# Merging the node rows: one product per group of five node tiles in SBUF instead of one per tile with PSUM scratch

## What was changed

In `merge_nodes` the coefficients are no longer written to a PSUM tile of their own but over `be` and `ga` in SBUF. The three operations on each tile (weight the sum, weight the own row into PSUM, add) become three on each group of five tiles, and the own rows' product lies in a new SBUF tile, `selfx`, for which there is one buffer. The own rows' product now comes first of the three. The semaphore `agg` counts groups instead of tiles, so TensorE waits for the group of a tile. Nothing else is changed.

```diff
         agg = sbuf(nc, tmp, nm + "agg", [T, NT, H, D])
+        selfx = sbuf(nc, tmp, nm + "selfx", [T, TG, H, D])
...
-        ps_c = psum(nc, tmp, nm + "ps_c")
-        ps_s = psum(nc, tmp, nm + "ps_s")
...
-                    coef(dve.tensor_tensor(ps_c[0:T, th(g)], flat(be, g), flat(den, g), ALU.mult))
-                    coef(dve.tensor_tensor(ps_c[0:T, NT * H + g * TG * H:NT * H + (g + 1) * TG * H], flat(ga, g), flat(den, g), ALU.mult))
+                    coef(dve.tensor_tensor(flat(be, g), flat(be, g), flat(den, g), ALU.mult))
+                    coef(dve.tensor_tensor(flat(ga, g), flat(ga, g), flat(den, g), ALU.mult))
...
                 for g in range(NT // TG):
                     coefficients(g)
-                    for t in range(g * TG, (g + 1) * TG):
-                        of = lambda first: ps_c[0:T, first + t * H:first + (t + 1) * H].unsqueeze(2).to_broadcast([T, H, D])
-                        own = ps_s[0:T, 0:H * D].rearrange("p (h f) -> p h f", f=D)
-                        weighted(dve.tensor_tensor(agg[:, t, :, :], one[:, t * H:(t + 1) * H, 0:D], of(0), ALU.mult))
-                        weighted(dve.tensor_tensor(own, lay.x_node[:, t, :].unsqueeze(1).to_broadcast([T, H, D]), of(NT * H), ALU.mult))
-                        dve.tensor_tensor(agg[:, t, :, :], agg[:, t, :, :], own, ALU.add).then_inc(s["agg"], 1)
+                    ag = agg[:].rearrange("p t h f -> p (t h) f")[:, th(g), :]
+                    ts = slice(g * TG, (g + 1) * TG)
+                    weighted(dve.tensor_tensor(selfx[:],
+                                               lay.x_node[:, ts, :].unsqueeze(2).to_broadcast([T, TG, H, D]),
+                                               ga[:, ts, :].unsqueeze(3).to_broadcast([T, TG, H, D]), ALU.mult))
+                    weighted(dve.tensor_tensor(ag, one[:, th(g), 0:D],
+                                               flat(be, g).unsqueeze(2).to_broadcast([T, TG * H, D]), ALU.mult))
+                    dve.tensor_tensor(ag, ag, selfx[:].rearrange("p t h f -> p (t h) f"), ALU.add).then_inc(s["agg"], 1)
                     if g:
                         leave(g - 1)
...
                 def turn(t):
-                    pe.wait_ge(s["agg"], t + 1)
+                    pe.wait_ge(s["agg"], t // TG + 1)
```

## What the kernel has to compute

```python
def gatv2_layer(x, src, dst, Wl, Wr, att, bias, n_nodes, heads):
    xl = (x @ Wl).reshape(N, heads, Dh)
    xr = (x @ Wr).reshape(N, heads, Dh)
    e = jax.nn.leaky_relu(xl[src] + xr[dst], NEG_SLOPE)
    logits = jnp.einsum('ehd,hd->eh', e, att)
    m = jax.ops.segment_max(logits, dst, num_segments=n_nodes)
    a = jnp.exp(logits - m[dst])
    denom = jax.ops.segment_sum(a, dst, num_segments=n_nodes)
    alpha = a / denom[dst]
    out = jax.ops.segment_sum(alpha[:, :, None] * xl[src], dst, num_segments=n_nodes)
    return out.mean(axis=1) + bias
```

## The kernel as it stood

| | before |
|---|---|
| time, median of 3 | 4089.57 us (4086.79 to 4091.06) |
| time of the profiled execution | 4089.57 us |
| its span | 4087.8 us |
| PE busy (TensorE matmul) | 3300.5 us, 81% |
| PEld busy (TensorE weight load) | 2212.1 us, 54% |
| DVE busy (VectorE) | 2805.8 us, 69% |
| ACT busy (ScalarE) | 1702.7 us, 42% |
| POOL busy (GpSimd) | 2877.9 us, 70% |
| mean granted TensorE clock | 0.898 |

### One profiled run, no edit

How to read it: one execution, slowest core, us unless ns; L and a number is a source line. 1 busy time by engine, 2 the same in 40 slices (tenths; PEclk the granted TensorE clock), 3 DMA queues, 4 the chain that set the end, 5 groups by cost and what they waited for, 6 DMA issues and landing times. The chain is left out here.

```text
span 4087.8 us, 76312 instructions
## 1 busy us (share of the span) xinstructions
PE 3300.5 (81%) x24219; PEld 2212.1 (54%) x24219; DVE 2805.8 (69%) x6824; ACT 1702.7 (42%) x3682; POOL 2877.9 (70%) x2229
## 2 busy tenths in 40 slices
PE   0499999999999999995259877777777778557886
PEld 0246666666666666674236555554555555346663
DVE  3558888888888888876628755555555566478872
ACT  3254444444444444422124433333333332156651
POOL 4488888887777777423778888888888883568860
PEclk9899999999999999977579988888888887589897
DMA  2233333333333333322124433333333332112220
GB/s 58 50 65 87 81 88 86 87 86 85 88 85 84 82 87 85 71 63 74 43 50 87 83 70 72 68 68 68 67 69 72 68 69 44 36 34 44 43 48 28
DMA packets 612701, 277.99 MB, mean 68 GB/s; under 512 B 450601, under 2 KB 572877, under 8 KB 611716
## 3 DMA queue, kind: packets, MB, share of 16 engines
q1 hardware_dynamic: 263920, 103.06, 11.5%
q0 software_dynamic: 110784, 80.17, 11.2%
q10 hardware_dynamic: 237600, 89.88, 9.0%
HBM read 164.01 MB, written 106.40 MB: 66 GB/s over the span
## 5 line engine op out<-in xcount | busy, mean ns | idle before, releaser
L900 PE MATMUL L_e_ps_z<-L_e_xT,L_w_abs 128*128 128x500 f32 x2700 | 1499.9, 642 | 0.0
L825 POOL DMA_INDIRECT L_e_xs<-in_x_dram,src_idx x880 | 1192.0, 1355 | 339.3 <-issue 261.0
L825 POOL DMA_INDIRECT L_e_xs<-x_d,src_idx x820 | 1077.5, 1314 | 253.3 <-issue 249.7
L951 PEld LDWEIGHTS L_e_ps_v<-L_e_xs,L_e_p 125*128 125x128 f32 x5400 | 856.4, 203 | 628.2 <-issue 571.9
L995 ACT ACTIVATE L_e_rl<-L_e_ps_z 128x500 f32<-128x500 f32 x1350 | 793.0, 587 | 880.8 <-PE L_e_ps_z L900 880.8
L951 PE MATMUL L_e_ps_v<-L_e_xs,L_e_p 125*128 125x65 f32 x5400 | 792.9, 273 | 12.1 <-DVE L_e_acc L1179 10.6
L1179 DVE SCALAR_TENSOR_TENSOR L_e_acc<-L_e_acc,L_e_row,L_e_ps_v 128x130 f32<-128x130 f32 (+1 forms) x1440 | 450.1, 313 | 423.3 <-PE L_e_ps_v L951 282.0
L887 PE MATMUL L_e_ps_x<-ident,L_e_xs 125*64 125x125 f32 x1800 | 289.0, 286 | 309.6 <-DMA L_e_xs<-x_d,src_idx 253.1
L988 ACT ACTIVATE L_e_xT<-L_e_ps_x 128x500 f32<-128x500 f32 x450 | 264.3, 587 | 620.2 <-PE L_e_ps_x L890 603.3
L900 PEld LDWEIGHTS L_e_ps_z<-L_e_xT,L_w_abs 128*128 128x128 f32 x2700 | 426.5, 197 | 78.1 <-issue 24.5
L1162 DVE TENSOR_TENSOR L_e_p<-L_e_ohc,L_e_ae 125x640 f32<-125x640 f32 x540 | 427.4, 819 | 0.2 <-PE L_e_ps_v L951 0.2
(11 more groups left out here) (304 smaller groups left out, 3654.2 us busy)
## 6 DMA issues: line engine op xcount, KB each, us to landing
L_v_d<-L_e_acc ACTq DMA_DIRECT2D x225, 260.0 KB, 3.0
L_e_dlb<-dloc_d SPq DMA_DIRECT2D x90, 468.8 KB
L_v_d<-L_e_acc ACTq DMA_DIRECT2D x225, 130.0 KB, 2.8
L_e_xw<-x_d SPq DMA_DIRECT2D x1800, 12.0 KB
L_e_xs<-in_x_dram,src_idx POOLq DMA_INDIRECT x900
L_e_xs<-x_d,src_idx POOLq DMA_INDIRECT x900
L_e_lim<-limits_d SPq DMA_DIRECT2D x180, 39.1 KB
g_xs<-x_d,src_idx POOLq DMA_INDIRECT x240, 3.0
```

What stands on the lines that cost most here:

```text
L825: pool.indirect_dma_start(xs[c.slot(XR)][:, n, 0:D], None, lay.x_rows, bass.IndirectOffsetOnAxis(k.src_idx[:, u:u + 1], 0)).then_inc(gath[ ...
L900: pe.matmul(ps_z[part % ZR][:, 0:QT], lay.w_abs[:, part * 128:(part + 1) * 128], xT[q][:], start=True, stop=True).then_inc(s["z_ready"], 1)
L951: ins = pe.matmul(ps_v[u // 2 % 2][:, u % 2 * VX + v * XW:u % 2 * VX + (v + 1) * XW], p[st % 3][:, u % NQ, v, :, :].rearrange("e n h -> e ...
```

## A guess before measuring

First layer: VectorE and TensorE alternating, +4.5 us despite about 10 us less VectorE work; second layer: TensorE's chain sets the end, +2.7 us. The sum is +7.2 us, 4097 us, range 4090 to 4103.

## On the chip

Run time went up by 0.63%.

| | before | after |
|---|---|---|
| time, median | 4090.32 us (4086.79 to 4092.04, 4 runs) | 4116.13 us (4115.34 to 4116.28, 4 runs) |
| ratio, 95% interval | | 1.0063 (1.0046 to 1.0082) |
| time and span of the profiled execution | 4089.57, 4087.8 us | 4112.72, 4110.9 us |
| mean granted TensorE clock | 0.898 | 0.896 |

The account below looks back on a forecast made before the run.

Parts of the forecast that it names:

- VectorE's gain: Both merges: 12 of 15 fixed parts of about 0.16 us fall away per group, about 10 us of VectorE work per layer.
- The second layer: Second merge: TensorE's chain sets the end; its first transpose waits for a group's weighting, +2.7 us, nothing won back.
- The first layer: First merge: later first transpose, VectorE stands some 3.5 us, then engines alternate at some 10.5 us per group; +4.5 us taken.
- The tail: First merge's end: after the last weighting, near 1922, five tiles at 1.83 us remain instead of two or three.
- The faster outcome that the prediction weighed: VectorE sets the first layer's pace, TensorE holds full clock: 10 us off, 4 to 5 return, second layer adds 2.7; 4086 us.
- more low clock: First merge's last copy ends at 1935 instead of about 1932.5 where TensorE's waits bring the low clock more often.
- the place changes little: VectorE's weighting operations: having the operands in PSUM or SBUF changes little.

## Afterwards

### Why the prediction was wrong

The forecast was 4097 us, 7 us more than before, with up to 4103 allowed; the kernel took 4116.13.

- **VectorE's gain: right, a little high.** It was put at about 10 us per layer. One operation of 2560 elements took 2825 ns where five of 512 took 5 x 0.69 us, and VectorE's work with its gaps in the first merge fell by 8.7 us.
- **The second layer: right.** The forecast was that TensorE sets the end there and that only its later first transpose counts, +2.7 us. It measured +3.2 us (55.01 to 58.20), with TensorE busy 10.00 of 10.00 us at a granted clock of 0.50 (1.2 GHz) in the middle. VectorE's waits there (4.2 us ahead of each copy of a group, and 2.58 us for the second group's rows) fell while TensorE had work.
- **The first layer: the step that failed.** The forecast was one stand of VectorE, of some 3.5 us, while TensorE catches up on group 0, and from there an alternation at VectorE's pace of 10.5 us per group. The first stand came, 3.82 us, but its size was luck. TensorE was not behind: it had itself waited 0.44 us for group 1, and VectorE then stood until TensorE had transposed two tiles of it. The forecast put nothing on the same wait ahead of the later copies, which measured 6.55, 6.72 and 6.72 us, and a group took about 17 us. The tail was too short as well: from the end of the last weighting to the end of the last copy it was forecast at 10.5 to 13 us and measured 17.4, four of its five tiles at the low clock. The first merge grew by 21.9 us instead of 4.5. The faster outcome that the prediction weighed, 4086 us, rested on the same step, VectorE at its own pace.

**The main cause** is a cycle of waits between VectorE and TensorE. VectorE copies out group g-1 before it begins group g+1, and those rows are complete only when TensorE has transposed two tiles of group g, since it transposes one tile ahead. While each tile was signalled for itself, TensorE had done those two tiles before VectorE was through with group g: in the first merge no copy but the last waited. With one signal per group those two tiles begin only when VectorE is through, and it stands for them: 23.8 us ahead of the first four copies. With the old operations kept and only TensorE's wait set to the group's last tile the kernel took 4128.41 us, 37 more than before: 26.4 of them in the first merge, and 10.4 in the second, where VectorE's narrow operations made each group long enough for TensorE to run dry too. With the changed kernel's copies moved one group later, and nothing else, the first merge went from 86.8 to 71.4 us and the kernel took 4102.79.

**The low clock made it dearer.** The granted clock of the first merge fell from 0.83 to 0.70 (1.00 is 2.4 GHz); after pauses of 6.19, 4.95 and 2.04 us TensorE began the next group at 0.50, and VectorE then waits 6.7 us for two tiles, against 3.8 at full clock. With unused transposes in three of the pauses the clock stood at 1.00 for the last two groups, the tail took 11.6 us instead of 17.4, and the merge was 8.5 us shorter. The forecast had more low clock only as an aside of 2.5 us. The Trainium skill describes the same for waits on DMA in "TensorE: Matmul & The Clock Gate", section "HAM oscillation — how this bites in real kernels": waits between bursts of matmuls bring the clock down, so that each burst starts slow. The trace agrees for these waits on VectorE, with 0.50 at the start of all three groups.

**Operands in SBUF slowed GpSimd, which was a small part.** The forecast said that the place changes little. For VectorE that held (696 ns on average for 512 elements, with its scratch in PSUM and in SBUF). The gathers did not stay as they were; GpSimd's timeline of the kernel after:

```profile
1865.89 1.21 POOL L1271 DMA_INDIRECT L_n_v<-L_v_d,row_idx  x1 [0.30 <-issue]
1867.41 3.32 POOL L1271 DMA_INDIRECT L_n_v<-L_v_d,row_idx  x1 [0.30 <-issue]
1871.03 2.56 POOL L1271 DMA_INDIRECT L_n_v<-L_v_d,row_idx  x1 [0.30 <-issue]
1873.89 2.55 POOL L1271 DMA_INDIRECT L_n_v<-L_v_d,row_idx  x1 [0.30 <-issue]
1876.75 3.83 POOL L1271 DMA_INDIRECT L_n_v<-L_v_d,row_idx  x1 [0.30 <-issue]
```

A gather of 1.21 us takes up to 3.83 while VectorE is in operations of 2.82 us. All 25 took 1.21 us before. Each gather that is stretched ends 1.1 us after such an operation does: the second of the rows shown ends at 1870.73, and VectorE's operation that was running when it began at 1869.65:

```profile
1866.82 2.83 DVE L1327 TENSOR_TENSOR L_n_selfx<-x,L_n_ga 125x2560 f32<-125x2560 f32 x1
```

The Trainium skill, "SBUF — State Buffer", section "Who interferes with whom", states that a VectorE instruction with two SBUF inputs contends with a GpSimd instruction that reads SBUF; the gather, which reads its indices there, agrees with that. The same section tells of a probe in which `tensor_tensor` didn't stall a DMA; for this gather the measurement shows otherwise, and it decides. In the changed kernel this cost 1.15 us of waiting, since the lock-step gave the gathers time. With the copies one group later VectorE waited 7.6 us for rows. With narrow operations and the scratch in SBUF gathers took 1.71 us at most and the kernel 4092.25 us, no clear difference from before.

With the copies moved the kernel is still 11.4 us above the one before (4102.79 against 4091.36). Its trace shows, in the first merge, about 9 us less of VectorE's work, 7.6 us more of waiting for gathered rows and 7.7 us more of waiting in the tail (11.7 against 4.0), +6.5 in all, and +2.6 us in the second merge. The rest lies outside the merges, where the change does nothing and the traces differ by more than that. That the 7.6 us are due to the stretched gathers is read from the trace and was not tried by itself in that kernel.

### What to carry to other kernels

Before a signal is made coarser, follow each wait of the signalling engine into the other engine's program order: if what it waits for stands behind work that needs the next signal, the fine signal was hiding a cycle, and the coarse one puts the whole round trip on the path once per group. In the first merge before, that wait shows no row, so it has to be found in the order of the instructions and not in the table of waits; in the second it did show, up to 2.2 us ahead of a copy, and cost nothing while TensorE had work. And price such a round trip at TensorE's low clock, since the pauses that it makes bring that clock: here 6.7 us instead of 3.8.

### What the runs showed of the hardware

VectorE operations with both inputs in SBUF stretch GpSimd's indirect gathers from 1.21 us to as much as 3.83 us. In these traces it is one operation that holds a gather: all 55 gathers of 1.25 us or more, in the four kernels whose weighting has such operands, end 1.1 us after an operation that was running when they began. So the longest gather is 1.0 us longer than one operation: 1.41 us with operations of 0.42, 1.71 with 0.70, 2.50 with 1.49 and 3.83 with 2.82. VectorE's mean times did not change.

TensorE's clock fell in spite of a pause that was mostly filled: after 3.71 us of unused transposes at 1.00 and 2.58 us of standing still it was at 0.50 for more than 6 us, whereas after 3.71 us of them and 1.22 or 1.31 us of standing still it was at 1.00.
